# Second attention with the scores taken twice: queries on the partitions for the maxima, keys on the partitions for the exponentials

## The diff under test

A pair of heads (512 columns: 2 heads of 256 queries) is the new unit, eight pairs a batch. The first scores, with the queries on the partitions, serve only a maximum, taken bank by bank. The four columns of maxima of a pair go by DMA into one more row (`TOP`) of the transposed queries, whose partner in the keys is -1, so that a second matmul with the keys on the partitions gives scores less their maximum. ScalarE takes the exponential of one block of 128 keys by 512 columns, from PSUM, with the mask as its bias. The values get columns of ones, so that the sums come out of the value matmul. The high parts are made by ScalarE (key group 0) and VectorE (groups 1 to 3), the low parts by GpSimd (groups 0 to 2) and VectorE (group 3); the tiles of the probabilities and of both parts have one buffer each. Every engine has its own order of steps.

```diff
-        prob = [sb(f"prob{i}", [P, SKP]) for i in range(PROBS)]
-        pt_hi, pt_lo = ([sb(f"{n}{i}", [P, KT, S], F32R) for i in range(2)] for n in ("pt_hi", "pt_lo"))
+        prob = sb("prob", [P, KT, PAIR])
+        prob_hi, prob_lo = (sb(n, [P, KT, PAIR], F32R) for n in ("prob_hi", "prob_lo"))
...
-        ps_s = ctx.enter_context(nc.psum_tensor("a1_ps_s", [P, CHUNKS, BANK], F32))
-        ps_t = ctx.enter_context(nc.psum_tensor("a1_ps_t", [P, TURN_BANKS, BANK], F32))
+        ps_s = ctx.enter_context(nc.psum_tensor("a1_ps_s", [P, SBANKS, BANK], F32))
+        ps_c = ctx.enter_context(nc.psum_tensor("a1_ps_c", [P, CBANKS, BANK], F32))
+        ps_t = ctx.enter_context(nc.psum_tensor("a1_ps_t", [P, BANK], F32))
...
+    for n in range(pairs):
+        at = KT * n
+        for j in range(16):
+            put("pe", at - 18.3 + 0.8 * j, "rows", n, j)
+            put("dve", at - 17.5 + 0.8 * j, "max", n, j)
+        for j in range(2):
+            put("dve", at - 11.85 + 6.4 * j, "top", n, j)
+            put("sp", at - 11.8 + 6.4 * j, "top", n, j)
+        for c in range(KT):
+            put("pe", at + c - LEAD, "columns", n, c)
+            put("act", at + c + 0.5, "exp", n, c)
+            put("pe", at + 13.7 + 0.83 * c, "pv", n, c)
+        put("act", at + 5.2, "high", n, 0)
+        put("dve", at + 7.7, "high", n, 1)
+        put("dve", at + 11.2, "high", n, 2)
+        put("dve", at + 13.7, "high", n, 3)
+        put("pool", at + 7.3, "low", n, 0)
+        put("pool", at + 9.6, "low", n, 1)
+        put("pool", at + 13, "low", n, 2)
+        for i, c in enumerate(KGROUPS[3]):
+            put("dve", at + 15.3 + 1.2 * i, "low", n, c)
+        put("act", at + 25.3, "take", n)
...
+                    elif kind == "top":
+                        sp.wait_ge(top_ok, (nb * PAIRS + n) * 2 + j + 1)
+                        stand(sp, sp_passed)
+                        for q in range(QT):
+                            sp.dma_start(f(qq[n // 2 % 2][TOP:TOP + 1, n % 2 * 2 + j, q * P:(q + 1) * P]),
+                                         f(top[:, n % 2, j * QT + q:j * QT + q + 1])).then_inc(top_in, 16)
...
+                    elif kind == "low":
+                        split_of(pool, HIGH, high_of, nb * PAIRS + n, j)
+                        k = chunks(j)
+                        nc.gpsimd.tensor_tensor(prob_lo[:, k, :], prob[:, k, :], f(prob_hi[:, k, :]),
+                                                ALU.subtract).then_inc(low_pool, 1)
...
+                        nc.tensor.matmul(ps_s[:, j % SBANKS, 0:CW], qq[g % 2][0:OFF + 1, i, q * P:(q + 1) * P],
+                                         kk[g % 2][0:OFF + 1, c * CW:(c + 1) * CW],
+                                         start=True, stop=True).then_inc(rows_full, 1)
...
+                        if j == 0:
+                            pe.wait_ge(top_in, (nb * PAIRS + n) * 64 + 64)
+                        pe.wait_ge(exp_ok, nb * CHUNK + n * KT + j + C)
+                        nc.tensor.matmul(ps_c[:, (n * KT + j) % CBANKS, :], kk[g % 2][0:TOP + 1, j * P:(j + 1) * P],
+                                         qq[g % 2][0:TOP + 1, n % 2 * 2:n % 2 * 2 + 2, :].rearrange("p h s -> p (h s)"),
+                                         start=True, stop=True).then_inc(columns_full, 1)
...
+                        nc.tensor.matmul(ps_o[:, :], v, prob_hi[:, j, :], start=j == 0, stop=False)
+                        mm = nc.tensor.matmul(ps_o[:, :], v, prob_lo[:, j, :], start=False, stop=j == KT - 1)
...
+                        nc.scalar.activation(prob[:, j, :], ps_c[:, (n * KT + j) % CBANKS, :], ACT.Exp,
+                                             bias=bias[:, j:j + 1], scale=1.0).then_inc(exp_ok, 1)
...
+                        dve.wait_ge(rows_full, (nb * PAIRS + n) * ROWSETS + j + 1)
+                        nc.vector.tensor_reduce(tops[:, n % 2, j // CHUNKS, j % CHUNKS:j % CHUNKS + 1],
+                                                ps_s[:, j % SBANKS, 0:CW], AX.X, ALU.max).then_inc(scored, 1)
...
+                        nc.vector.tensor_copy(prob_hi[:, k, :], prob[:, k, :]).then_inc(high_dve, 1)
...
+                        low = nc.vector.tensor_tensor(prob_lo[:, j, :], prob[:, j, :],
+                                                      f(prob_hi[:, j, :]), ALU.subtract)
```

More of the change, by code:

```diff
@@ L1015 @@
 HD1, NH1, G1, HPG1 = 16, 16, 4, 4
-PAD = -3.0e38
+ROWS = 4 * HD1
+TOP, OFF = ROWS + 4, ROWS + 5
+FAR = 2.0 ** 100
+PAIR = 2 * S
 def second_plan():
[L1024 to L1061, removed]
@@ L1064, in second_attention, with put @@
-def second_attention(nc, x, out, ctxT, mask, alibi, wq, wkv, wo):
[L1069 to L1074, removed]
+    pairs, begin = NH1 // 2, 24
+    LEAD = 2.5
+    work = {e: [] for e in ("pe", "act", "dve", "pool", "sp")}
+    def put(e, at, kind, n=0, j=0):
+        work[e].append((at + KT * pairs, (kind, n, j, 1)) if at < begin else (at, (kind, n, j, 0)))
@@ new lines, in second_plan @@
+    put("sp", -79, "load_x")
+    put("sp", -78, "load_ctx")
+    put("sp", -77, "load_mask")
+    put("dve", -64, "ln")
+    put("pool", -63.5, "rstd")
+    put("dve", -63, "xn")
+    put("pe", -61, "xt")
+    put("act", -60, "xt")
+    put("pe", -58.4, "qp")
+    put("act", -57.4, "qp")
+    for j, at in enumerate((-54, -38.5, -35.5, -32.5)):
+        put("pe", at, "kv", 0, j)
+        put("act", at + 1, "kv", 0, j)
+    put("dve", -59, "mask")
+    put("pool", -43.8, "pad")
+    put("act", -44.2, "queries")
@@ new lines, in second_plan @@
+    put("pool", -43.7, "queries")
+    put("act", 0, "bias")
+    put("pool", 21, "keep")
+    for g in range(G1):
+        at = 26 * (g - 1)
+        put("act", at - (10.6 if g else 4.9), "keys", g)
+        put("pool", at - (10 if g else 4.4), "keys", g)
+        for i, (kind, j) in enumerate((("kt", 0), ("qt", 0), ("kt", 1), ("kt", 2), ("kt", 3), ("qt", 1))):
+            put("pe", at + 0.6 + 1.2 * i, kind, g, j)
+            put("act", at + 1.6 + 1.2 * i, kind, g, j)
+    for j in range(4):
+        put("dve", 5.6 + 2.5 * j, "values", 0, j)
@@ new lines, in second_plan @@
+    last = KT * pairs
+    for j in range(2):
+        for i, kind in enumerate(("spread", "inv", "gather", "norm")):
+            put("dve", last + 0.4 + 13 * j + 0.8 * i, kind, j)
+    for q in range(QT):
+        put("pe", last + 18.2 + 2 * q, "wo", q)
+        put("dve", last + 19.2 + 2 * q, "wo", q)
+    put("sp", last + 22, "store")
+    return {e: [s for _, s in sorted(w, key=lambda x: x[0])] for e, w in work.items()}
+HIGH = {"act": (0,), "dve": (1, 2, 3)}
+LOW = {"pool": (0, 1, 2), "dve": (3,)}
@@ L1076, in second_attention @@
+def second_attention(nc, x, out, ctxT, mask, alibi, wq, wkv, wo):
+    orders = second_plan()
+    ring = Ring(orders["pe"], ("xt", "kv", "qp", "kt", "qt", "wo"), 1)
+    PAIRS = NH1 // 2
+    CHUNK = PAIRS * KT
+    ROWSETS = 2 * QT * CHUNKS
+    SBANKS, CBANKS = 2, 4
+    C, CP = 1, 8
     with ExitStack() as ctx:
@@ L1129, in is_free, with all_full, batches, chunks @@
         def is_free(eng, part, b, step, done):
-            bank = ring.bank(part, step)
-            eng.wait_ge(bank_free[bank], ring.tenants(part, b, step) + done + C)
-            return ps_t[:, bank, :]
+            eng.wait_ge(bank_free, ring.tenants(part, b, step) + done + C)
+            return ps_t[:, :]
         def is_full(eng, part, b, step):
             eng.wait_ge(bank_full, ring.before(part, b, step) + 1 + C)
-            return ps_t[:, ring.bank(part, step), :]
-        def batches(eng, body):
-            body(0, -1, [s for s in steps if s[-1]])
+            return ps_t[:, :]
+        def all_full(eng, part, b):
+            eng.wait_ge(bank_full, ring.before(part, b) + C)
+        def batches(eng, order, body):
+            body(0, -1, [s for s in order if s[-1]])
             if B > 1:
                 with eng.Fori(0, B - 1) as b:
-                    body(1, b, steps)
-            body(2, B - 1, [s for s in steps if not s[-1]])
+                    body(1, b, order)
+            body(2, B - 1, [s for s in order if not s[-1]])
+        def chunks(j):
+            return slice(KGROUPS[j][0], KGROUPS[j][-1] + 1)
+        def split_of(eng, by, sems, pair, j):
+            who = [e for e in by if j in by[e]][0]
+            eng.wait_ge(sems[who], pair * len(by[who]) + by[who].index(j) + 1)
+        high_of, low_of = {"act": high_act, "dve": high_dve}, {"pool": low_pool, "dve": low_dve}
+        def lanes(n):
+            g = n // 2
+            return slice(g * P // G1, (g + 1) * P // G1), slice(n % 2 * 2, n % 2 * 2 + 2)
         block = ctx.enter_context(nc.Block())
@@ L1173, in _, with batch @@
-            batches(sp, batch)
+            def batch(part, b, order):
+                for kind, n, j, nxt in order:
+                    nb = b + nxt
+                    if kind == "load_x":
+                        sp.wait_ge(x_kept, nb + C)
+                        stand(sp, sp_passed)
```

(186 more changed lines are left out.)

297 lines of the change are left out of this document (74 added, 223 removed).

## The computation

```python
Q = (query @ Wq).reshape(b, q_len, G, Hpg, dh) / math.sqrt(dh)     # b=8, q_len=256, G=4, Hpg=4, dh=16
K = (key @ Wk).reshape(b, kv_len, G, dh)                           # kv_len=1601
V = (value @ Wv).reshape(b, kv_len, G, dh)
scores = jnp.einsum('bqghd,bkgd->bghqk', Q, K) + m * rel           # rel = key place - query place
scores = jnp.where(mask[:, None, None, None, :], scores, neg)
w = jax.nn.softmax(scores, axis=-1)
out = jnp.einsum('bghqk,bkgd->bqghd', w, V).reshape(b, q_len, G * Hpg * dh) @ Wo
```

## Where the time went without the edit

| what | before |
| --- | --- |
| median of 3 runs | 4109.04 us |
| the profiled execution | 4114.43 us, span 4112.3 us |
| PE, DVE, ACT, POOL busy over the span | 87%, 75%, 65%, 44% |
| from 2900 to 3000 us: PE, DVE, ACT, POOL busy | 92.88, 79.34, 79.15, 14.83 us of 100 |
| transposes of the probabilities (L1332, PE) | 3328 instructions |
| granted TensorE clock, 2900 to 3000 us | 0.98 |

### One profiled run, no edit

How to read it: one execution, slowest core, us unless ns; L and a number is a source line. 1 busy time by engine, 2 the same in 40 slices (tenths; PEclk the granted TensorE clock), 3 DMA queues, 4 the chain that set the end, 5 groups by cost and what they waited for, 6 DMA issues and landing times. The chain is left out here.

```text
span 4112.3 us, 81674 instructions
## 1 busy us (share of the span) xinstructions
PE 3592.8 (87%) x24716; PEld 3299.7 (80%) x24716; DVE 3069.7 (75%) x5555; ACT 2693.3 (65%) x5427; POOL 1790.2 (44%) x1239
## 2 busy tenths in 40 slices
PE   5999999999999999999857799999998999974994
PEld 4888888888888888898846687878877878864994
DVE  5787777878778787787749588778887888873553
ACT  4766667667676666677622387777876878753773
POOL 2676666665666666667610311102112011005665
PEclk9999999999999999999978899999999999986997
DMA  5656557566565565655520100000000000024663
GB/s 136 170 134 153 155 137 186 128 160 153 138 174 133 152 167 126 180 140 138 137 64 20 59 1 26 2 25 26 1 26 18 9 26 1 4 84 175 225 226 122
DMA packets 247954, 425.36 MB, mean 103 GB/s; under 512 B 53168, under 2 KB 220080, under 8 KB 241968
## 3 DMA queue, kind: packets, MB, share of 16 engines
q1 hardware_dynamic: 203456, 356.81, 30.9%
q10 hardware_dynamic: 40960, 54.56, 5.1%
q0 software_dynamic: 3072, 8.39, 0.6%
HBM read 176.86 MB, written 39.32 MB: 53 GB/s over the span
## 5 line engine op out<-in xcount | busy, mean ns | idle before, releaser
L411 POOL TENSOR_TENSOR a_pt_lo<-a_pt_lo,a_pt_hi 128x768 fp32r<-128x768 f32 (+1 forms) x512 | 1051.1, 2087 | 668.2 <-ACT a_pt_hi L585 668.2
L1469 DVE TENSOR_TENSOR a_pt_lo<-a_ps_t,a_pt_hi 128x384 fp32r<-128x384 f32 (+1 forms) x1024 | 571.8, 586 | 182.1 <-ACT a_pt_hi L1410 180.9
L1410 ACT CAST a_pt_hi<-a_ps_t 128x384 fp32r<-128x384 f32 (+1 forms) x1024 | 470.2, 515 | 162.4 <-PE a_ps_t L1332 160.6
L695 DVE CUSTOM_DVE_ANT_0 a_prob<-a_ps_s,a_mask 128x832 f32<-128x832 f32 x512 | 503.8, 1011 | 76.3 <-DMA a_pt_lo<-a_prob 36.3
L590 ACT ACTIVATE a_prob<-a_prob,a_negmax 128x1664 f32<-128x1664 f32 x256 | 432.0, 1688 | 172.4 <-DVE a_negmax L702 160.4
L424 PE MATMUL a_ps_o<-a_pt_hi,a_v_hi 128*128 128x256 f32 x1664 | 487.3, 293 | 44.7 <-POOL a_pt_lo L411 44.5
L1332 PE MATMUL a_ps_t<-a_ident,a_prob 128*128 128x128 f32 x3328 | 498.4, 285 | 26.5 <-DVE a_pt_lo L1469 15.5
L1487 DVE CUSTOM_DVE_ANT_0 a_prob<-a_ps_s,a_mask 128x804 f32<-128x804 f32 x512 | 486.8, 988 | 43.4 <-PE a_ps_s L1325 20.3
L684 DVE STREAM_TRANSPOSE a_prob<-a_prob 128x1664 f32<-128x1664 f32 x256 | 485.7, 1897 | 21.1 <-issue 20.8
L1332 PEld LDWEIGHTS a_ps_t<-a_ident,a_prob 128*128 128x128 f32 x3328 | 374.8, 144 | 128.9 <-DVE a_pt_lo L1469 91.2
L425 PE MATMUL a_ps_o<-a_pt_hi,a_v_lo 128*128 128x256 f32 x1664 | 473.8, 285 | 0.0
(11 more groups left out here) (278 smaller groups left out, 8740.1 us busy)
## 6 DMA issues: line engine op xcount, KB each, us to landing
a_pt_lo<-a_prob SPq DMA_DIRECT2D x1536, 104.0 KB, 3.0
a_pt_lo<-a_prob ACTq DMA_DIRECT2D x512, 104.0 KB, 3.2
f_w_raw<-in_w SPq DMA_DIRECT2D x23, 1536.0 KB, 6.5
f_w_raw<-in_w SPq DMA_DIRECT2D x23, 768.0 KB, 8.2
a_wq_g<-in_wq SPq DMA_DIRECT2D x32, 512.0 KB, 3.9
a_wo_g<-in_wo SPq DMA_DIRECT2D x32, 512.0 KB, 3.6
ctx_own<-in_ctxT SPq DMA_DIRECT2D x8, 1664.0 KB, 7.1
a_ctx_lo<-ctx_own SPq DMA_DIRECT2D x8, 1664.0 KB, 8.5
```

The lines of the kernel that those rows point to most:

```text
L411: nc.gpsimd.tensor_tensor(lo, f(lo), f(hi), ALU.subtract).then_inc(pt_low, 1)
L695: nc.vector.tensor_tensor_reduce(prob[head % SIDES][:, q, k].rearrange("p (c k) -> p c k", c=2), ps_s[:, 2 * c:2 * c + 2, 0:CW0], maskt[:, ...
L1410: nc.scalar.copy(pt_hi[head % 2][:, k0:k0 + w, q * P:(q + 1) * P], ps[:, 0:w * P].rearrange("p (k s) -> p k s", k=w)).then_inc(high_ok, 1)
L1469: nc.vector.tensor_tensor(pt_lo[head % 2][:, k0:k0 + w, q * P:(q + 1) * P], ps_t[:, bank, 0:w * P].rearrange("p (k s) -> p k s", k=w), f(p ...
```

## Forecast, written ahead of the run

TensorE was taken to bound the second attention before, VectorE after: 15.7 us work plus 1.5 waits, 17.2 a pair, 2.7 less; 64 pairs save 173 us, less some 20 for fill and drain. Forecast 3955 us, range 3860 to 4130.

## Measured

The edit cost 2.9% of the run time.

The changed kernel took 4226.68 us (median of 4 runs, 4218.78 to 4234.72), the kernel before beside it 4107.52 us: a ratio of 1.029, with a 95% interval of 1.0266 to 1.0313. It is slower, outside the predicted range.

A forecast was written before the change was run, and what follows sets the result against it.

The forecast's parts named there:

- 15.7 us of work: Second attention, VectorE per pair: maxima 9.2 us, three roundings 3, three subtractions 2.1, batch work 1.4; sum given as 15.7.
- 1.5 us for all waits: Second attention, per pair: waits between orders from single buffers, the DMA of the maxima and two banks for maxima, 1.5 us.
- 159 us a batch and 19.9 a pair: Second attention before the change: a batch's first step recurs seven times in 1112.8 us, read as these times.
- the 2.7 us a pair that it hoped to save: Second attention: 17.2 us a pair after the change, 2.7 less than before; 64 pairs give 173 us.
- TensorE did stop being the limit: Second attention: TensorE, busy 93%, loses 52 transposes a pair and stops being the limit; VectorE becomes it.
- a maximum 0.569 us: VectorE, second attention: 16 maxima of 402 columns a pair, about 1.2 ns a column plus fixed part, about 9.2 us.
- GpSimd's three subtractions: GpSimd, second attention: 5120 columns a pair at 2.3 ns, 11.8 us, and 13.7 with splits.
- an undisturbed copy: VectorE, second attention: three roundings of 1536 columns a pair, at the 694 ns of a 1024-column copy, 3 us.
- The exponential from PSUM: ScalarE, second attention: 13 exponentials of 512 columns a pair at about 0.59 us, 7.6 us of some 13.5.
- count of 172 matmuls a pair: TensorE, second attention: matmuls of a pair fall from 172 to 55 with the wider value products.
- The prediction's strongest way to the other side: Six VectorE roundings and subtractions a pair lose 1.2 us each to GpSimd: 22.9 us a pair, kernel about 4300; slower: 0.18.
- A longer fill and drain: Second attention stage: a longer fill and drain takes some 20 us off the 173 us gained over 64 pairs.

## Afterwards

### Why the prediction was wrong

The main cause: VectorE's copies from SBUF to SBUF, and the few other operations like them, stand still while GpSimd's long subtractions run. In the changed kernel a copy of 1536 columns took 1.965 us in the mean, and each of the 149 copies (of 192) that started beside a subtraction ended some 0.82 us after it did. With GpSimd's subtractions cut to two columns of each block and nothing else changed the copy took 0.961 us, and the kernel went from 4227 to 3990 us, 3% faster than before the change. The prediction priced the copies as if VectorE ran alone.

- The step that failed. The prediction gave VectorE 15.7 us of work for a pair of heads (the change's unit, 64 to the stage), with each copy at the duration of one that had met nothing on GpSimd, and added 1.5 us for all waits, 17.2 together. In the six full batches a pair took 22.1 us: 18.2 of work on VectorE and 3.9 of idling. With GpSimd's subtractions cut short it took 18.8: 14.3 of work and 4.5 of idling. So the collisions cost 3.9 us of VectorE's time a pair, 3.0 of them in the three copies, the rest in the copies of the values, the conversion of the mask and VectorE's own subtractions. The 3.3 us between 22.1 and 18.8, 64 times, are some 210 of the 236 us; most of the rest is in the filling and draining.
- A second term that failed: the waits, put at 1.5 us and measured at 3.9, and at 4.5 without the collisions. Most of it is VectorE's wait for TensorE's first scores, which come a bank of 402 keys at a time: 206.6 us over the stage in the changed kernel and 226.6 us without the collisions, so it is no part of what the collisions cost. Whether more banks would remove it stays open: with two banks moved over from the second scores the kernel took 4545 us, because the second scores' matmuls then waited 362.9 us for exponentials where they had waited 24.1.
- A misreading of the trace of before: the prediction divided seven intervals between first steps by seven, 159 us a batch and 19.9 a pair. The first interval, 101.4 us, is the filling of the stage; the six full batches took 168.5 us each, 21.1 a pair. So the 2.7 us a pair that it hoped to save would have been 3.9 by its own sum.
- Luck. Without the collisions the kernel took 3990 us, near the forecast of 3955, but not for the forecast's reasons: the pair's waits were 3.0 us more than forecast, the work was 1.4 us less (neighbouring instructions overlap by some tens of ns, and the sum added whole durations), and the pair of before was 1.2 us longer than was read.
- Which engine bounds it. TensorE did stop being the limit, 93 to 78 us busy in 100, and its longest waits in the stage are for VectorE's maxima. That VectorE's time now sets the pace is shown by the run with GpSimd's subtractions cut short, where 193 us less in the copies made the kernel 236 us shorter. But VectorE is not full: over the six batches it and TensorE are both 82% busy and wait for each other. TensorE's granted clock fell from 0.98 to 0.87 there; it is not shown to cost anything, as VectorE's idling did not shrink when the clock came back to 0.95 with GpSimd's subtractions cut short.
- Durations of single instructions. Nearly all were right: a maximum 0.569 us (sixteen make 9.1 us, 9.2 was forecast), VectorE's subtraction 0.68 in the median (0.69), GpSimd's three subtractions 4.59 + 2 x 3.57 = 11.7 us (11.8), an undisturbed copy 0.91 (1.0). The exponential from PSUM took 0.688 us instead of 0.59, which ScalarE, 56 us busy in 100, could bear. The forecast's count of 172 matmuls a pair before the change is wrong: the transposes (52), the scores (16) and the value products (52) make 120; no term of its sum rests on it.
- The prediction's strongest way to the other side, that VectorE's copies and subtractions lose time to GpSimd, was the right mechanism, with too small a chance (0.18). It had six operations lose 1.2 us each. The three copies lost 1.00 each, but the three subtractions only 0.08 in the mean (0.766 us against 0.685 with GpSimd cut short), because only 9 of the 192 started beside a GpSimd subtraction; those nine took 1.67 to 3.85 us.
- The evidence was in the trace of before: a subtraction of 512 columns on VectorE took 0.68 to 4.27 us in the first attention, where GpSimd subtracts beside it. In the second attention GpSimd was 15% busy, so the durations read there could not show what 57% would do.
- A longer fill and drain was put at 20 us. From the first normalization to the last output the stage took 1352.9 us before, 5 more than eight full batches; after, 1464.3 us, 52 more. So it was 47 us; with GpSimd's subtractions cut short the excess was 27 us, 22 more than before, so about half of it comes from the collisions too.

### What to carry to other kernels

Before giving GpSimd work because it is idle, look at what VectorE does at the same time: long subtractions there make VectorE's copies from SBUF to SBUF wait for their ends, and both engines' busy shares hide it, since the waiting is counted as busy. In a trace, compare the minimum of an instruction with its median, and the ends of the long ones with the ends of the other engine's. If the two must run together, put the copies on ScalarE (139 us here) or cut GpSimd's instruction into pieces (80 us here, though GpSimd's own busy time grew by a quarter); both together, or another order of the two engines' steps, were not tried.

To learn how long a repeated unit takes, leave out the first interval of a stage: here it was 101.4 us where the full ones were 168.5.

### What the runs showed of the hardware

The waiting is not for everything on VectorE. In the changed kernel all 1024 maxima from PSUM took 0.511 to 0.579 us, though some 400 of them started beside a GpSimd subtraction, and the transposes of 512 columns from SBUF to SBUF 0.694 to 0.712 us in 32 instances, nine of them beside one. The copies of 1536 columns took 0.908 to 4.417 us, the conversion of a mask of just 13 columns 0.165 to 4.432 us, the copies of 480 columns of values up to 2.918 us. Whichever of these three kinds started beside a subtraction ended a fixed time after it: 0.82, 0.03 and 0.27 us. With GpSimd's subtractions cut short the mask took 0.164 to 0.174 us.

The Trainium skill, in SBUF — State Buffer, section "Who interferes with whom", says that a copy which uses VectorE's second port, and GpSimd, exclude each other for a whole instruction, that a reduction on this chip never does so, and that ScalarE waits for no one. These traces agree: 1.965 us against 0.961 for the copy, 0.569 and 0.570 for the reduction, 1.478 us for ScalarE's copy beside the same subtractions. That the copies use the second port is inferred from their waiting; no run shows it directly. The same section says that a VectorE operation with two inputs in SBUF contends with a GpSimd operation that reads SBUF; the trace agrees: all nine subtractions of VectorE that started beside one of GpSimd's waited for it, up to 3.85 us against a median of 0.68.
